# A two-layer attention and expert kernel: new order of its beginning, idle products on TensorE, v copied by ScalarE, filled rows, slots written out

**Profiler page.** The page is one execution under the profiler, slowest core; times in us unless marked ns, Lnnn a source line. Parts: engine busy times, 40 slices in busy tenths (PEclk is TensorE's granted clock), DMA queues, the critical chain, the costliest instruction groups (busy, mean ns, idle before and its releaser), DMA issues.

```text
span 739.5 us, 20931 instructions
## 1 busy us (share of the span) xinstructions
PE 617.1 (83%) x6008; PEld 355.4 (48%) x6009; DVE 478.8 (65%) x1364; ACT 415.6 (56%) x974; POOL 437.5 (59%) x958
## 2 busy tenths in 40 slices
PE   2699999986989999897788888888888885399993
PEld 1354555553555555443333343344443343299992
DVE  1354777775577766767777777667767844367773
ACT  2124666564365654456666666666656663177772
POOL 6123777774577766643566565556554665257774
PEclk9999999999799987669988988889888998599997
DMA  4635576554255443444343443334333210423320
GB/s 119 113 78 132 142 188 136 116 113 95 60 112 118 88 88 88 87 88 89 81 95 82 78 93 87 94 88 96 84 83 81 49 46 16 139 86 93 89 72 14
DMA packets 76620, 68.35 MB, mean 92 GB/s; under 512 B 10724, under 2 KB 67703, under 8 KB 76544
## 3 DMA queue, kind: packets, MB, share of 16 engines
q1 hardware_dynamic: 67632, 55.79, 35.0%
q0 software_dynamic: 2960, 6.91, 2.5%
q10 hardware_dynamic: 5952, 4.73, 2.4%
HBM read 44.36 MB, written 22.71 MB: 91 GB/s over the span
## 4 chain that ended last, share of the span: by engine, by line
PE 70%; DVE 9%; issue 8%; ACT 5%; POOL 4%; DMA 2%; SPq 1%; DVEq 0%; POOLq 0%; ACTq 0%
PE ps_acc L562 15%; PE ps_max L493 15%; PE ps_max L500 5%; DVE negmax L958 5%; PE ps_x L610 5%; PE ps_mv L583 4%; PE ps_max L755 4%; PE ps_acc L620 4%; PE ps_acc L634 3%; PE ps_acc L767 3%; PE ps_exp L531 2%; PE ps_acc L627 2%; PE ps_mv L767 2%; PE ps_exp L755 2%; PE ps_x L602 2%
## 5 line engine op out<-in xcount | busy, mean ns | idle before, releaser
L958 DVE TENSOR_REDUCE negmax<-ps_max 128x2 f32<-128x512 f32 (+1 forms) x448 | 303.0, 684 | 165.8 <-PE ps_max L493 83.6
L793 ACT ACTIVATE probs<-ps_exp 128x512 f32<-128x512 f32 x448 | 259.2, 595 | 120.2 <-PE ps_exp L531 114.8
L493 PE MATMUL ps_max<-qk_ops 48*128 48x256 bf16 (+1 forms) x1024 | 188.9, 285 | 64.1 <-DVE negmax L958 37.6
L531 PE MATMUL ps_exp<-qk_ops 51*128 51x256 bf16 (+1 forms) x1024 | 179.4, 280 | 2.1 <-ACT probs L793 1.7
L493 PEld LDWEIGHTS ps_max<-qk_ops 48*128 48x128 bf16 x1024 | 65.5, 99 | 158.4 <-issue 70.4
L562 PE MATMUL ps_acc<-probs,v_aug 128*32 128x256 f32 (+1 forms) x2048 | 139.6, 395 | 0.2 <-ACT probs L793 0.2
L1285 POOL TENSOR_SCALAR_AFFINE_SELECT probs<-probs 128x256 f32<-128x256 f32 (+1 forms) x192 | 91.2, 486 | 60.1 <-ACT probs L793 58.5
L562 PEld LDWEIGHTS ps_acc<-probs,v_aug 128*32 128x32 f32 x2048 | 57.2, 117 | 61.1 <-issue 34.0
L500 PE MATMUL ps_max<-causal_g,shifted_b 64*128 64x256 bf16 (+2 forms) x384 | 83.8, 302 | 0.0
L1298 POOL CAST m_parts<-negmax 128x16 bf16<-128x16 f32 x64 | 12.7, 198 | 105.3 <-DVE negmax L958 97.9
L531 PEld LDWEIGHTS ps_exp<-qk_ops 51*128 51x128 bf16 x1024 | 64.8, 98 | 7.0 <-ACT probs L793 5.4
(11 more groups left out here) (143 smaller groups left out, 960.4 us busy)
## 6 DMA issues: line engine op xcount, KB each, us to landing
parts_dram<-parts SPq DMA_DIRECT2D x32, 384.0 KB, 3.3
qk_ops<-parts_dram SPq DMA_DIRECT2D x64, 192.0 KB
qk_ops<-parts_dram SPq DMA_DIRECT2D x64, 128.0 KB
trow<-rows_dram SPq DMA_DIRECT2D x39, 130.0 KB, 2.1
qk_ops<-parts_dram SPq DMA_DIRECT2D x64, 64.0 KB
x_dram<-yn SPq DMA_DIRECT2D x16, 129.0 KB, 5.5
xin<-x_dram SPq DMA_DIRECT2D x16, 129.0 KB, 2.3
xin<-in_L_attn_x_dram SPq DMA_DIRECT2D x16, 128.0 KB, 2.4
```

Source lines behind the costliest of these rows:

```text
L493: last = nc.tensor.matmul(bank[:, a * nk:(a + 1) * nk], q_ops[at:at + PAIR_ROWS, r, h, blk * P:(blk + 1) * P], k_ops[at:at + PAIR_ROWS, r, ...
L531: last = nc.tensor.matmul(bank[:, w * nq:(w + 1) * nq], k_ops[at:end, r, h, kb * P:(kb + 1) * P], q_ops[at:end, r, h, q0:S], start=(w == 0 ...
L793: nc.scalar.activation(probs[:, hf, u], ps_exp[u % 2][:], ACT.Exp, scale=SCALE).then_inc(exp_done, 1)
L958: nc.vector.tensor_reduce(dst, src, AX.X, ALU.max, negate=True).then_inc(max_reduced, 1)
```

**Timings so far.**

| what | value |
|---|---|
| time, median of 3 runs | 736.52 us (735.36 to 746.31) |
| the profiled execution's own time | 741.66 us |
| its span in the profile | 739.5 us |
| TensorE busy (products) | 617.1 us, 83% |
| VectorE busy | 478.8 us, 65% |
| GpSimd busy | 437.5 us, 59% |
| ScalarE busy | 415.6 us, 56% |
| share of the chain that ended last | TensorE 70%, VectorE 9%, issue 8%, ScalarE 5%, GpSimd 4% |

**Task.**

```python
x = layernorm(x + causal_attention(x, Wq, Wk, Wv, Wo, bo))          # 16 heads of 8 features
hn = layernorm(x) * ln1_g + ln1_b
q, k, v = hn @ wq + bq, hn @ wk + bk, hn @ wv + bv                  # 16 heads of 8
x2 = x + (softmax(q @ k.T / sqrt(8)) @ v) @ wo + bo1
hn2 = layernorm(x2) * ln2_g + ln2_b
e = argmax(hn2 @ gate_w + gate_b)                                   # one expert for each token
x3 = x2 + relu(hn2 @ w1[e] + b1[e]) @ w2[e] + b2[e]
out = layernorm(x + x3)
```

**Modification.**

- The slots of every engine are written out, all 38 of them; the loops are gone.
- The constants are made in another order: the ones in `k_ops` are filled by VectorE, GpSimd fills `q_ops` with zeros in their place, and the constants that are needed later are made in slot -1. The loads of `b1` and `b2` go from GpSimd's queue to ScalarE's, in slot -2.
- TensorE makes 5 idle products of 512 columns once the identity is there, and 36 more at slot -2; nothing reads them.
- The scores use more rows of a row group: 61 in place of 48 for the maxima, 64 in place of 51 for the exponential. The rows added hold zeros on q's side and ones on k's.
- v is copied out of PSUM by ScalarE in two instructions for each job, not by VectorE in four. The bias of v is no longer added to v: `bv @ wo` is added once to the output bias of layer 1.

```diff
-M_ROWS = PAIR_ROWS + TERMS
+MAX_ROWS = P // 2 - TERMS
...
-def run_slots(eng, slot):
-
-    for n in range(-AHEAD, 4):
-        slot(n // 2, n % 2, n)
-    with eng.Fori(1, 3) as i:
-        for r in range(4):
-            slot(2 * i + r // 2, r % 2, 4 + r)
-    for n in range(12, 20):
-        slot(n // 2, n % 2, n)
-    with eng.Fori(5, 7) as i:
-        for r in range(4):
-            slot(2 * i + r // 2, r % 2, 20 + r)
-    for n in range(28, 34):
+def run_slots(slot):
+
+    for n in range(-AHEAD, JOBS + 2):
         slot(n // 2, n % 2, n)
...
-                    last = nc.tensor.matmul(bank[:, a * nk:(a + 1) * nk], q_ops[at:at + PAIR_ROWS, r, h, blk * P:(blk + 1) * P],
-                                            k_ops[at:at + PAIR_ROWS, r, h, 0:nk], start=(a == 0), stop=(a == n_parts - 1),
+                    last = nc.tensor.matmul(bank[:, a * nk:(a + 1) * nk], q_ops[at:at + MAX_ROWS, r, h, blk * P:(blk + 1) * P],
+                                            k_ops[at:at + MAX_ROWS, r, h, 0:nk], start=(a == 0), stop=(a == n_parts - 1),
...
-                at, end = hf * ROWS_G, hf * ROWS_G + M_ROWS
+                at, end = hf * ROWS_G, (hf + 1) * ROWS_G
...
+            def keep_busy(times):
+
+                for _ in range(times):
+                    nc.tensor.matmul(ps_exp[0][:], ident_b[:], ident_b[:].unsqueeze(1).to_broadcast([P, 4, P]),
+                                     start=True, stop=True, skip_group_check=True)
+
             pe.wait_ge(consts_ready, IDENT_STEPS)
-            pe.wait_ge(first_in, 32)
+            keep_busy(5)
...
             def slot(i, par, n):
                 if n == -2:
+                    pe.wait_ge(consts_ready, MASK_STEPS)
+                    keep_busy(36)
+                if n == -1:
                     pe.wait_ge(consts_in, 16 * N_CONSTS)
-                    pe.wait_ge(consts_ready, CONST_STEPS)
-                if n == -1:
                     pe.wait_ge(biases_in, 16 * 2)
...
                 if n == 0:
                     pe.wait_ge(biases_ready, 1)
+                    pe.wait_ge(bv_spread, 1)
+                    nc.tensor.matmul(ps_acc[1][:, 0:D], bv_rep[:], w_out[:, 1], start=True, stop=True,
+                                     skip_group_check=True).then_inc(bv_projected, 1)
...
+            def copy_v(i, par, n):
+
+                k, p = n + 1, (par + 1) % 2
+                job = 2 * i + par + 1
+                act.wait_ge(v_scored, job + 1)
...
+                for blk in range(BLK):
+                    head = v_aug[:, p, blk].rearrange("p (w a) c -> p w (a c)", a=2)
+                    dst = bass.AP(head.tensor, head.offset, [head.ap[0], [64, HH], [48, 2], [1, HD]])
+                    ins = nc.scalar.activation(dst, ps_mv[:, blk * P:(blk + 1) * P].rearrange("p (w a d) -> p w a d", w=HH, a=2),
+                                               ACT.Copy)
+                ins.then_inc(v_ready, 1)
...
+            for r in range(AHEAD):
+                nc.vector.memset(k_ops[:, r].rearrange("p h s -> p (h s)").bitcast(U32), ONE_ONE).then_inc(ones_ready, 1)
...
-            for r in range(4):
-                made(nc.gpsimd.memset(k_ops[:, r].rearrange("p h s -> p (h s)").bitcast(U32), ONE_ONE))
-            made(nc.gpsimd.memset(minus_half[:], -0.5))
...
-            nc.gpsimd.dma_start(b1_in[:], b1.rearrange("e (c f) -> (e c) f", f=P)).then_inc(biases_in, 16)
-            nc.gpsimd.dma_start(b2_all[:], b2.partition_broadcast(P)).then_inc(biases_in, 16)
+            for r in range(AHEAD):
+                made(nc.gpsimd.memset(q_ops[:, r].rearrange("p h s -> p (h s)").bitcast(U32), 0))
+            assert n_const[0] == MASK_STEPS
             zero_fill = nc.gpsimd.to_reg(0.0)
...
+
+            def make_late_consts():
+                made(nc.gpsimd.memset(minus_half[:], -0.5))
...
             def slot(i, par, n):
+                if n == -1:
+                    make_late_consts()
```

More of the change, by code:

```diff
@@ L147, in seq_postln_kernel @@
         ln1 = sb("ln1", [P, 2])
-        bv_all = sb("bv_all", [P, D])
+        bv_col = sb("bv_col", [P, 1])
+        bv_rep = sb("bv_rep", [P, P])
         bo_all = sb("bo_all", [P, 2, D])
@@ L253, in seq_postln_kernel @@
         zeros_ready = sem("zeros_ready")
+        ones_ready = sem("ones_ready")
         b1_turned = sem("b1_turned")
@@ L274, in seq_postln_kernel @@
         v_ready = sem("v_ready")
+        bv_spread = sem("bv_spread")
+        bv_projected = sem("bv_projected")
+        bias_folded = sem("bias_folded")
         acc_copied = sem("acc_copied")
@@ L328, in seq_postln_kernel @@
         N_CONSTS = 6 + 2 + 2 + 3 + 2 + 2
+        MASK_STEPS = 13
         CONST_STEPS = 22
@@ L389, in load_ops @@
                 else:
-                    hold(sp, consts_ready, CONST_STEPS)
+                    hold(sp, ones_ready, AHEAD)
+                    hold(sp, consts_ready, MASK_STEPS)
                 heads = slice(hf * HH, (hf + 1) * HH)
@@ L405, in load_max @@
                 k, p = n + d, (par + d) % 2
-                at = hf * ROWS_G + PAIR_ROWS
+                at = hf * ROWS_G + MAX_ROWS
                 hold(sp, m_rows_ready, 2 * (2 * i + par + d) + hf + 1)
@@ L433, in _ @@
                 sp.dma_start(ln1[:, t:t + 1], v.unsqueeze(1)).then_inc(consts_in, 16)
-            sp.dma_start(bv_all[:], bv.partition_broadcast(P)).then_inc(consts_in, 16)
+            sp.dma_start(bv_col[:], bv.unsqueeze(1)).then_inc(consts_in, 16)
             for t, v in enumerate((ln2_g, ln2_b)):
@@ L454, in slot @@
                     load_max(i, par, n, 1, 1)
-            run_slots(sp, slot)
+            run_slots(slot)
         @block.tensor
@@ L608, in score_qk @@
                 if t == 0:
+                    if k == 0:
+                        pe.wait_ge(first_in, 32)
                     pe.wait_ge(xT_ready, 2 * i + par + 5)
@@ L728, in slot @@
                     pe.wait_ge(biases_ready, 1)
+                    pe.wait_ge(bv_spread, 1)
+                    nc.tensor.matmul(ps_acc[1][:, 0:D], bv_rep[:], w_out[:, 1], start=True, stop=True,
+                                     skip_group_check=True).then_inc(bv_projected, 1)
                 step(i, par, n, 0)
+                if n == 0:
+                    pe.wait_ge(bias_folded, 1)
                 step(i, par, n, 1)
-            run_slots(pe, slot)
+            run_slots(slot)
             rank((JOBS + 2) // 2, 0, JOBS + 2)
@@ L841, in second_qk @@
                 nc.scalar.activation(parts[:, p, 1:5:3], rest[:], ACT.Copy).then_inc(qk_second, 1)
+            def copy_v(i, par, n):
+                k, p = n + 1, (par + 1) % 2
+                job = 2 * i + par + 1
+                act.wait_ge(v_scored, job + 1)
+                if k == 0:
+                    act.wait_ge(zeros_ready, 2)
+                if k >= 2:
+                    act.wait_ge(pv_done, 2 * (job - 1))
+                for blk in range(BLK):
[4 more added lines that the diff above has]
+                ins.then_inc(v_ready, 1)
             def copy_acc(i, par, n, d, hf):
@@ L880, in step @@
                         copy_ooT(i, par, n)
+                    if u == MAX_TURN[n < B] + 2 and hf == 0 and is_job(n + 1):
+                        copy_v(i, par, n)
                     if u == 5 and hf == 0 and is_job(n - 2) and layer_of(n - 2) == 1:
@@ L888, in slot @@
             def slot(i, par, n):
+                if n == -2:
+                    act.dma_start(b1_in[:], b1.rearrange("e (c f) -> (e c) f", f=P)).then_inc(biases_in, 16)
+                    act.dma_start(b2_all[:], b2.partition_broadcast(P)).then_inc(biases_in, 16)
                 if n == -1:
@@ L898, in slot @@
                 step(i, par, n, 1)
-            run_slots(act, slot)
+            run_slots(slot)
             pad_regions(act, range(1, E, 2))
@@ L974, in rest_qk @@
                 ins.then_inc(qk_rested, 1)
[L976 to L993, removed]
             def invert_denominators(i, par, n, d, hf):
@@ L1141, in step @@
                             scale_o(i, par, n, -1, 1)
-                        if u == MAX_TURN[n < B] + 2 and is_job(n + 1):
-                            copy_v(i, par, n)
                         if u == 7 and routed:
@@ L1169, in slot @@
                     dve.wait_ge(consts_ready, CONST_STEPS)
+                    nc.vector.tensor_copy(bv_rep[:], bv_col[:].to_broadcast([P, P])).then_inc(bv_spread, 1)
                 step(i, par, n, 0)
+                if n == 0:
+                    dve.wait_ge(bv_projected, 1)
+                    nc.vector.tensor_tensor(bo_all[:, 1], ps_acc[1][:, 0:D], bo_all[:, 1], ALU.add).then_inc(bias_folded, 1)
                 step(i, par, n, 1)
-            run_slots(dve, slot)
+            run_slots(slot)
             for t in range(3):
@@ L1314, in add_bias @@
                 hold(pool, xres_in[par], 16 * (i + 1))
+                if n == B:
+                    hold(pool, bias_folded, 1)
                 if n >= 1:
@@ L1411, in _ @@
```

(31 more changed lines are left out.)

**Outcome.** Faster: a run takes 4.5% less time than it did.

The changed kernel takes 703.25 us (median of 4 runs, 701.06 to 719.16) where the kernel before takes 735.94. The ratio is 0.9549, with a 95% interval from 0.9512 to 0.9585. A run over 1.5% above the quickest of its kernel counts as slow, and the ratios, as the times in the experiments (702.38 us for the changed kernel, 735.36 for the one before), leave slow runs out, while the ranges hold all runs. The profile of the kernel before, at 741.66 us, lies 5.7 us above its median.

The account below looks back on a forecast made before the run. TensorE was taken to set the pace, except for waits at the beginning and the loop's back edge. Savings of 4 + 14 + 11 + 4 + 1 + 2 = 36 us took 736.5 to 700; predicted 702 us, range 682 to 722.

Parts of the forecast that it names:

- The beginning: Kernel start: with half the fills on VectorE and late constants moved, GpSimd is free near 8.5, about 4 us off.
- The clock at the start: From 60 to 80 us TensorE runs at its lower level; idle products and filled rows lift it early, 14 us off.
- The back edge: Loop's jump, GpSimd gap of 6.76 us: straight slots remove about 7 us and some 4 of low clock.
- The second loop: Loop where GpSimd has less to do: straight slots perhaps save 4 us.
- the waits by register: Waits by register that go with the loops: perhaps 1 us saved.
- The rows in the second layer: Second layer: filled rows make the clock fall less often, worth nothing to some 10 us, counted at 2.
- The copy of v: Copy leaves VectorE (0.41 us of the chain in one early slot) and lands on ScalarE; counted as nothing.
- The other side: Straight code stalls at several places, four times about 11 us: near 745 us; within 2% either way had 0.12.

**Why the prediction was right or wrong.**

The forecast was 702 us, about 736.5 less a sum of 36; the time is 703.25. The total came out by luck: its terms erred by about as much in opposite ways. Terms are measured below in the two profiles, cut at the first exponential of each of the 32 jobs (jobs 0 to 15 are layer 0, 16 to 31 layer 1); the profiles are 40.2 us apart.

**The main cause of the gain is the filled rows.** With 61 and 64 rows in place of 48 and 51 in the score products, and nothing else of the change, the kernel took 715.6 us where the kernel before took 732.3 on that chip. The interval of that ratio, 0.9579 to 1.0010, just reaches past 1, but all four runs lie below all seven of before. The products do the same work on the same columns, and at full clock a slot of layer 0 lasts 14.9 us with either number of rows. What differs is how much of the time TensorE is granted its full clock: with the rows alone, over jobs 13 to 16 the granted share went from 0.72 to 0.88 and the stretch from 79.1 to 68.5 us, over jobs 17 to 27 from 0.89 to 0.95 and from 212.1 to 202.6 us. Over all nine profiles, from 240 us to the fall with which the expert part begins, the five kernels with filled rows had the lower clock for 20.5 to 41.0 us and the four with 48 and 51 rows for 75.1 to 112.6. Putting the old numbers of rows back in the changed kernel took it from 702.4 to 726.2 us.

The second part is the straight slots: 723.6 us with them alone, and 715.9 for the changed kernel with the loops put back. The two gains do not simply add up: put into the kernel before they are worth 16.7 and 8.8 us, taken out of the changed kernel 24 and 13.5, and the whole change gives 33.

**The beginning, forecast at 4 us: mis-sized, 1.4 us.** GpSimd was indeed free early: its third split of q and k began at 8.91 us in place of 12.76, and the first store started 3.05 us sooner. The step that failed is that everything behind GpSimd would move with it: the store then waited for SyncE's issues of loads, which last until 10.8 us, and took 6.05 us to land in place of 4.36.

**The clock at the start, forecast at 14 us: mis-sized, 5.3 us.** The rows were read rightly: TensorE ran at its lower level though 1.00 stood beside it. The step that failed is that idle products and filled rows would lift the clock early enough for 14 us. The idle products lifted it at 14.8 us, but it fell at 25.1, while the first scores ran between waits for the maxima, and came up for good at 59.2 in place of 75.7. Without the idle products the kernel took 703.0 us, and the clock came up at 60.2. With filled rows it came up between 58.4 and 61.5 us in all five profiles; without them at 75.7, 71.7, 73.3 and once at 59.3.

**The back edge, forecast at 7 us of gap and 4 of low clock: right.** The slot behind it went from 25.6 to 14.9 us, and with the loops put back it took 26.9 and the kernel 715.9 us. The stall is GpSimd's alone, as forecast: with the loops its next instruction comes 6.0 to 7.4 us after its branch back, the other engines pass theirs at once and then wait for it. The page "Runtime: NRT & Kernel Launch" of the Trainium skill, under "Instruction fetch mechanics", says that a taken branch to code outside the part already fetched has to wait for its fetch. The trace agrees for GpSimd's first loop: in each of the three traced kernels with the loops, one 8 KB transfer of an instruction queue starts inside the gap, 2.1 us before GpSimd goes on. Which engine that transfer is for is not recorded, and it does not account for the whole gap.

**The second loop at 4 us: not had; the waits by register at 1: about half.** Jobs 17 to 27 took 202.3 us with the loops put back and 203.9 without. From 350 to 520 us TensorE has no gap over 1.3 us with loops either, and GpSimd goes on 0.22 us after its branch. Why one loop's jump costs GpSimd 6 us and the other's nothing stays open: its round is 346 recorded instructions long in the first loop and 249 in the second, but VectorE jumped back over 295 there without a stop. For the waits by register, jobs 2 to 7 and 9 to 12 became 0.3 and 0.2 us shorter.

**The rows in the second layer, counted at 2 of a possible 10 us: the large miss.** From the change of layers on, jobs 13 to 16 and 17 to 27 gave 21.5 us in the profiles (20.1 with the rows alone changed), part of it because the profiled run before lies 5.7 us above its median. The rows that said so were at hand in the trace of the kernel before (stretch, length, busy by engine, PEclk, DMA share, GB/s):

```profile
280.00:320.00 40.00, 36.52 (x299) 18.40 (x302) 25.48 (x60) 20.26 (x42) 24.05 (x58) 0.63 0.39 83
...
440.00:480.00 40.00, 34.44 (x322) 16.02 (x320) 28.00 (x82) 24.81 (x52) 23.45 (x46) 0.84 0.38 89
```

The granted clock was 0.63 from 280 to 320 us and 0.84 to 0.91 through most of layer 1, and it was not priced, although a steadier clock can give back up to half of the low time, as the mask pair takes 0.32 us at the lower level and 0.16 at the full one.

**The copy of v, counted at nothing: about right.** With v back on VectorE the changed kernel took 698.3 us, so moving it brought no gain and may cost 4 us.

**The other side, near 745 us by stalls of the straight code at several places,** did not come: from 150 to 260 and from 350 to 520 us the changed kernel's TensorE has no gap over 1.5 us, and with straight slots alone the kernel took 723.6 us.

**What to carry to other kernels.**

Read the clock from the duration of one kind of product, not only from the recorded share, and price every stretch in which it is low: that bounds what steadier work on TensorE can bring. Where products use few rows and the clock keeps falling, rows of zeros against ones cost no time here and kept it up for more of the time, while the clock that idle products had raised fell 4 us after the last of them. Where several engines stand still at once, look for the one that waits for nothing: here GpSimd alone stalled at the loop's jump. A total that comes out does not show that its terms are right: cut both traces at the same event and compare the stretches.

**What the runs showed of the hardware.**

The granted clock depended on the rows of the products and not only on how long TensorE was busy. In the kernel before, with 48 and 51 rows, TensorE was busy 20.00 of 20 us from 60 to 80 us, and yet the clock came up only at 75.7; with 61 and 64 rows it came up near 60 in all five profiles. Few rows do not always keep it down: in one of the four profiles with them it came up at 59.3. With few rows it also fell in the midst of steady work in two of the four, at 196 us (19.01 of 20 us busy) to the lower level (1.2 GHz) for 20.5 us and at 189.0 for 6.8; with straight slots alone it did not. With filled rows and straight slots it did not fall once between 61 and 260 us. The page "TensorE: Matmul & The Clock Gate" of the Trainium skill, in "Part 1: The HAM clock gate", says that a monitor sets the clock by how busy TensorE has been of late. The trace agrees that idle products raise it (at 14.8 us) and that a gap lowers it: it fell at 181.5 us in the kernel before, inside TensorE's gap of 6.61 us at the loop's jump. Busy time alone does not decide here, by the stretch from 60 to 75.7 us, and there the measurement decides. Whether the number of rows counts or the data in them was not tried: the added rows multiply zeros by ones.

GpSimd's jump back in the first loop cost it 5.96, 6.76 and 7.42 us in the three traced kernels with that loop, and 0.22 us in the second loop of each; the other engines' next instructions came within 0.3 us of theirs.
